# Loop of the first attention: value products strip by strip between the sets of scores, five sets of weights in a ring, ends of blocks shared with ACT and POOL

## The chip, the cores and the metric

The kernel runs on one core of a Trainium2 chip. The metric is the device time of one execution in microseconds, the median of several runs. The engines are TensorE (PE in the profile, its weight loads PEld), VectorE (DVE), ScalarE (ACT), GpSimd (POOL) and SyncE (SP, which starts most DMAs).

## What is computed

Four residual layers stand one behind the other on x (2048 tokens of 128 numbers): a windowed attention, routed experts, a second attention, and experts again. Only the first is changed. Cut to what matters it is:

```python
x = x + _L0_attn_ref(_layernorm(x), Wq, Wk, Wv, Wo)      # 16 heads of 8, window 128
q, k, v = _l2norm(proj(Wq)), _l2norm(proj(Wk)), proj(Wv)
attn = einsum('bhqd,bhkd->bhqk', q, k)
bias = where((rel < 0) | (rel >= 128), -1e30, -abs(rel) * slopes)
out = softmax(attn + bias) @ v
x + einsum('btd,ed->bte', out, Wo)
```

The next layer needs a layer norm of the result, and logits for its router (the argmax of a product with `router_w`).

## The kernel before, in words

Each engine has its own program, written out by hand in its final order. The order on one engine is the order of the code, and semaphores tie the engines together (`w.wait_ge(name, value)` ahead of an instruction, `.then_inc` behind it). A wait holds up everything behind it on its engine.

Keys are cut into 64 strips of 32 keys. A strip is seen by at most 160 queries. Heads are handled four at a time (four heads in the four row groups of TensorE), so a strip has four cells, one for each value of `g`. Three strips make a batch, whose 12 products of scores are laid out as four cells of three strips, 480 columns each. A **set** `u` is three such cells: 9 score products (TensorE, L374) into three banks of PSUM. There are 30 sets; the last two are small. The stages of a set:

- `scores(u)`, TensorE: the nine products. Two halves of six PSUM banks take turns (`wait_turn`), so a set may start when the turn before the last one has been emptied.
- `biased(u)`, DVE L517: adds the position bias and the mask, from PSUM to the buffer of weights in SBUF, 1440 columns.
- `weights(u)`, ACT L659: the exponential, in place.
- `pv(b)`, TensorE L396: value products and row sums of batch `b`, from the weights, accumulated in PSUM banks 6 and 7, one for each block of 256 queries (`out_bank`). A strip of 160 columns is eight products, four with values and four with ones. Each product leaves two records in the trace.

A block `k` of 256 queries ends with strip 8k+11. Then ACT copies the bank out (`out(k)`, L665), DVE transposes the sums, inverts them, transposes back (L525, L527, L530) and multiplies (L535): `normed(k)`. TensorE makes the output product (`output(k)`, L407), DVE adds it to x (L540) and to the router's logits (L542): `finished(k)`. Statistics follow on DVE (`stats(k)`, L548 and L551), and POOL turns them into the normed rows of the next layer, four tiles of 128 tokens at a time (`norm(g)`, L705 to L719). After `norm(3)` POOL sends the rows off to their experts (L1001).

The tokens are projected in four blocks of 512. Blocks 1 to 3 are finished inside the loop, behind sets 1, 7 and 13 (the table `SERVED`): `serve(b)` on TensorE (`expand`, L317, and `values`, L307, 64 small products) into three of the six banks that the sets use. These also take a turn. DVE empties two of the banks into queries and keys (`normal(b)`, L458 and L462). The third holds values, and is copied into `VB` head by head in four copies: two on DVE (L470), two on ACT (L620). POOL then makes the masked keys of the block (`keys(b)`, four instructions, L691), and widens the norms of the next (`wide(b)`, L684). The turn behind a serve is free when `qn`, `vbv` and `vba` have counted these copies; the set that needs it is number 3, 9 or 15.

Two lines set how TensorE's order interleaves: `ahead(b)`, the last set made before batch `b` (L222), and `output_before(k)`, the batch ahead of which `output(k)` stands (L227). DVE and ACT follow the same functions. SP starts a load of 2816 KB (the experts' weights `gu`, L1604) when 20 sets of scores have been made.

Of the kernel before, what the change touches and what calls it, by code (L numbers as in the profile page):

```python
# [190 lines left out]


# [77 lines left out]
def attention0_tensor(e, w, S, m):  # L270
# [107 lines left out]
    def pv(b):  # L378
        w.wait_ge("exp", set_of(4 * b + 3) + 1)
        for i, s in enumerate(strips_of(b)):  # L380
            q, end = max(0, 32 * (s - 4)), 32 * (s + 1)
            w.wait_ge("vba", 2 * (s // 16) + 2)
            w.wait_ge("vbv", 2 * (s // 16) + 2)
            while q < end:
                k = q // 256
                stop = min(end, 256 * (k + 1))
                first = s == 8 * k
                if k >= 2:
                    w.wait_ge("evo", k - 1)
                if k >= 3:  # L390
                    w.wait_ge("x1", 2 * (k - 2))
                for half, lhs in ((0, None), (1, m.ones4)):
                    for g in range(4):
                        x = (4 * b + g) % 12
                        c = 480 * x + 160 * i + q - 32 * (s - 4)
                        t = e.matmul(out_bank(m, k)[32 * g:32 * g + 32, 256 * half + q % 256:256 * half + q % 256 + stop - q],  # L396
                                     m.VB[:, s, g, :] if half == 0 else lhs, m.P[:, c:c + stop - q],
                                     start=first and half == 0, stop=True, skip_group_check=True)
                q = stop
# [11 lines left out]
    made = 0  # L411
    for b in range(NB):
        while made <= ahead(b):
            scores(made)
            if made in SERVED:
                serve(SERVED[made])
            made += 1
# [8 lines left out]
def attention0_vector(e, w, S, m):  # L426
# [79 lines left out]
    def biased(u):  # L506
# [4 lines left out]
        if x >= 10:  # L511
            w.wait_ge("pv", (x - 10) // 4 + 1)
# [1233 lines left out]
```

## Time and profile before

| what | value |
|---|---|
| median of 3 runs | 462.58 us (460.22 to 468.33) |
| the profiled execution's own time | 462.66 us |
| its span, first to last instruction | 460.9 us |
| loop of the first attention | 43.07 us to about 140.3 us |
| TensorE busy over the span | 380.2 us (83%) |
| DVE, ACT, POOL busy over the span | 261.1, 163.3, 141.0 us |
| mean granted TensorE clock | 0.888 of full speed |

The span is what the profiler sees between the first and the last instruction. The execution's own time is 1.8 us more. Busy shares are means over a kernel of very different stages. For a change inside one stage the stage's own waits count, and whether its end lies on the chain of work that ended last.

### The profile page before, as it was taken

What the parts mean: (1) busy time and instruction counts of PE and PEld (TensorE: products, weight loads), DVE (VectorE), ACT (ScalarE), POOL (GpSimd) and SP (SyncE); (2) the same over time, 40 slices, a digit from 0 to 9 for tenths busy, and PEclk for the clock granted to TensorE, in tenths of its full rate; (3) what the DMA queues carried; (4) which work ended last, traced back from release to release, by engine and by line L of the source; (5) the groups of instructions that cost most, each with busy time, mean ns of one, the idle gap of its engine ahead of it and who ended that gap; (6) DMA issues with size and microseconds to landing.
All of it is one profiled execution on the core that took longest, in us unless ns stands there. A gap on an engine that the chain in (4) does not pass through costs nothing.

```text
span 460.9 us, 12653 instructions
## 1 busy us (share of the span) xinstructions
PE 380.2 (83%) x5430; PEld 285.8 (62%) x5430; DVE 261.1 (57%) x708; ACT 163.3 (35%) x294; POOL 141.0 (31%) x191
## 2 busy tenths in 40 slices
PE   2889999887976706999913679999988998899997
PEld 1677888776856704777711336766765786566665
DVE  7336868876876001444429268776766689633332
ACT  1345547354541303333313222433332304333331
POOL 4012533441428772444425201112112200222221
PEclk9797899999995556999985578999998998899999
DMA  8970200006004112111130000000000000000000
GB/s 239 182 196 1 83 4 4 3 6 253 4 3 146 34 54 72 48 55 47 32 108 0 1 0 4 1 3 3 1 4 4 3 0 2 0 2 23 23 24 23
DMA packets 16199, 19.54 MB, mean 42 GB/s; under 512 B 1376, under 2 KB 14432, under 8 KB 15568
## 3 DMA queue, kind: packets, MB, share of 16 engines
q1 hardware_dynamic: 14896, 16.17, 13.1%
q0 software_dynamic: 1248, 2.57, 1.8%
q8 instruction: 43, 0.70, 0.7%
q14 instruction: 12, 0.10, 0.1%
HBM read 13.60 MB, written 5.13 MB: 41 GB/s over the span
## 4 chain that ended last, share of the span: by engine, by line
PE 64%; DVE 17%; POOL 6%; issue 5%; ACT 3%; DMA 3%; POOLq 0%; SPq 0%; DVEq 0%
PE ps L396 6%; PE ps L1228 4%; PE ps L1310 4%; PE ps L1197 4%; PE ps L374 4%; PE ps L795 3%; POOL xs L1001 3%; PE ps L778 3%; PE ps L779 3%; PE ps L1212 3%; DVE RP L517 3%; PE ps L1237 3%; PE ps L1289 3%; PE ps L1294 2%; PE ps L317 2%
## 5 line engine op out<-in xcount | busy, mean ns | idle before, releaser
L517 DVE TENSOR_TENSOR RP<-ps,RC 128x1440 f32<-128x1440 f32 (+2 forms) x30 | 46.5, 1573 | 8.0 <-PE ps L374 7.9
L659 ACT ACTIVATE RP<-RP 128x1440 f32<-128x1440 f32 (+2 forms) x30 | 40.2, 1340 | 30.1 <-DVE RP L517 30.1
L1562 POOL TENSOR_TENSOR RA<-RA,sm 128x512 f32<-128x512 f32 x18 | 18.8, 1047 | 89.5 <-DVE sm L1404 89.5
L1568 POOL TENSOR_TENSOR RP<-RP 128x512 f32<-128x512 f32 x16 | 16.7, 1042 | 73.4 <-DVE RP L1435 73.4
L396 PE MATMUL ps<-RP,RA 128*32 128x160 f32 (+4 forms) x736 | 33.1, 259 | 4.4 <-DVE LGS L542 3.1
L396 PE MATMUL ps<-RP,con 128*32 128x160 f32 (+4 forms) x736 | 33.0, 256 | 2.7 <-issue 2.7
L691 POOL TENSOR_SCALAR RA<-sm,con 128x512 f32<-128x512 f32 x13 | 20.4, 1587 | 43.4 <-DVE sm L462 43.4
L1009 POOL DMA_INDIRECT ys<-RP x23 | 22.0, 958 | 37.1 <-ACT RP L973 28.1
L374 PE MATMUL ps<-RC,RA 32*128 32x160 f32 x512 | 31.2, 320 | 0.9 <-DVE RA L470 0.6
L884 DVE TENSOR_TENSOR RP<-RP,ps 128x352 f32<-128x352 f32 x23 | 12.0, 521 | 30.5 <-ACT RP L967 30.5
L374 PEld LDWEIGHTS ps<-RC,RA 32*128 32x128 f32 x512 | 25.3, 191 | 5.1 <-issue 2.9
L1527 ACT ACTIVATE RA<-RA 128x512 f32<-128x512 f32 x18 | 11.3, 629 | 46.0 <-DVE RA L1397 46.0
L396 PEld LDWEIGHTS ps<-RP,RA 128*32 128x32 f32 x736 | 19.2, 110 | 9.1 <-DVE LGS L542 3.8
L1310 PE MATMUL ps<-RD,RP 128*128 128x128 f32 (+1 forms) x160 | 23.6, 285 | 0.5 <-DVE X L1442 0.5
L396 PEld LDWEIGHTS ps<-RP,con 128*32 128x32 f32 x736 | 21.7, 110 | 3.3 <-issue 3.0
L1237 PEld LDWEIGHTS ps<-RC,RA 128*32 128x32 f32 x576 | 14.0, 113 | 13.2 <-issue 9.9
L771 PE MATMUL ps<-con,RP 128*128 128x128 f32 x23 | 6.8, 297 | 18.4 <-DMA RP<-xs 17.9
L1310 PEld LDWEIGHTS ps<-RD,RP 128*128 128x128 f32 (+1 forms) x160 | 20.3, 190 | 2.6 <-issue 0.6
L1228 PE MATMUL ps<-RD,XNT 128*128 128x512 f32 x36 | 21.4, 677 | 0.0
L795 PE MATMUL ps<-RB,RP 128*128 x138 | 19.3, 276 | 0.6 <-ACT RP L973 0.6
L1289 PE MATMUL ps<-RD,XNT 128*128 128x512 f32 x32 | 19.6, 698 | 0.0
L1549 ACT ACTIVATE RP<-ps 128x512 f32<-128x512 f32 x16 | 9.6, 597 | 28.3 <-PE ps L1293 28.2
(245 smaller groups left out, 864.9 us busy)
## 6 DMA issues: line engine op xcount, KB each, us to landing
RA<-in_gu SPq DMA_DIRECT2D x1, 2816.0 KB, 10.2
RB<-in_dw SPq DMA_DIRECT2D x1, 1536.0 KB, 21.2
xs<-zero SPq DMA_DIRECT2D x1, 1483.5 KB, 15.9
RP<-xs SPq DMA_DIRECT2D x5, 258.0 KB, 2.7
RC<-in_tz SPq DMA_DIRECT2D x1, 1120.0 KB, 5.6
X<-in_x SPq DMA_DIRECT2D x4, 256.0 KB, 5.0
XN<-ys SPq DMA_DIRECT2D x4, 256.0 KB, 3.6
out<-X SPq DMA_DIRECT2D x3, 256.0 KB, 2.3
```

The source lines that it names most:

```text
L374: t = e.matmul(PS[turn_banks("set", u) + x % 3][:, 160 * i:160 * i + 160], m.KB[r, s, :, :], m.QT[r, 32 * s:32 * s + 160], start=True, sto ...
L396: t = e.matmul(out_bank(m, k)[32 * g:32 * g + 32, 256 * half + q % 256:256 * half + q % 256 + stop - q], m.VB[:, s, g, :] if half == 0 els ...
L517: e.tensor_tensor(out.rearrange("p k (i c) -> p k i c", i=n), bank.rearrange("p k (i c) -> p k i c", i=n), bias.unsqueeze(2).to_broadcast( ...
L659: e.activation(v, v, ACT.Exp).then_inc(S["exp"], 1)
L691: e.tensor_scalar(m.KB[:, 16 * b:16 * b + 16, h, :], m.KN.rearrange("p (t k) -> p t k", k=32), m.hmask[:, h:h + 1], None, ALU.mult).then_i ...
L795: t = e.matmul(PS[7][:, 0:128], m.HT[n % 2][:, 128 * k:128 * k + 128], m.DW[:, bass.ds(regs[n], 1), k, :], start=k == 0, stop=k == 2)
L1009: e.indirect_dma_start(out=m.ys, out_offset=bass.IndirectOffsetOnAxis(ap=m.ID[:, n:n + 1], axis=0), in_=m.Y[n % 4], in_offset=None).then_i ...
L1228: e.matmul(PS[5], m.XNT[:, a:a + 128], m.A, start=True, stop=True).then_inc(S["s1"], 1)
L1237: t = e.matmul(PS[6][32 * j:32 * j + 32, 128 * k:128 * k + hi - lo], m.AT[c % 4][:, 32 * h:32 * h + 32], m.TZ[:, h, lo + 6:hi + 6], start= ...
L1289: e.matmul(PS[c % 2], xt, m.W3[:, 0:512], start=True, stop=True)
L1310: t = e.matmul(PS[6][:, 0:128], m.HT2[c % 2][0:K, 128 * k:128 * k + 128], m.D3[0:K, k, :], start=k == 0, stop=k == 4)
L1562: e.tensor_tensor(heads32(m.AT[c % 4]), heads32(m.D1[c % 4]), over(m.R1_[c % 4], 32), ALU.mult).then_inc(S["at1"], 1)
```

## The change

- **Order on TensorE.** Batches of three strips are given up for single strips. After set `u` the strips up to `added_by(u)` follow, two or three of them, and nothing between sets 0, 1 and 2. Before set 3 is made there are no value products, as before. `output(k)` stands before strip 8k+22 for k up to 5.
- **Ring of weights.** Five buffers of 1440 columns in place of four (`XN`, which holds the normed tokens before the loop, lends the fifth), and the bias of set `u` waits for the strips that read set `u-5`.
- **Copies of values.** For blocks 1 to 3 DVE's two copies go to ACT, so ACT makes four: two after `weights(u)` and two after `weights(u+1)`.
- **Ends of blocks.** ACT's `out(k)` now goes ahead of the exponential of the set after which the last strip stands. DVE's multiply (L535) goes to POOL as `divided(k)` for k up to 6. DVE's two additions in `finished` become one of 272 columns, since x and the logits now lie side by side (136 columns for each tile of tokens).
- **Order on POOL.** The divisions stand at fixed places among `wide`, `keys` and `norm`.

```diff
-        self.P = RP[:, 0:5760]
+        self.sets = [RP[:, 1440 * k:1440 * k + 1440] for k in range(4)] + [XN[:, 0:1440]]
...
+    def cell(self, x, a, n):
+
+        return self.sets[x // 3 % 5][:, 480 * (x % 3) + a:480 * (x % 3) + a + n]
+
+    def cells(self, u, k, n):
+
+        return self.sets[u % 5][:, 0:480 * k].rearrange("p (k z) -> p k z", k=k)[:, :, 0:n]
...
-def ahead(b):
-
-    return min(NSET - 1, set_of(4 * b + 3) + 2)
+def needed(s):
+
+    return set_of(4 * (s // 3) + 3)
+
+
+def added_by(u):
+
+    return NSTRIP if u == NSET - 1 else max(0, min(NSTRIP, (9 * (u - 2) + 2) // 4))
+
+
+def last_strip(k):
+
+    return min(8 * k + 11, NSTRIP - 1)
+
+
+def set_before(s):
+
+    return next(u for u in range(NSET) if added_by(u) > s)
 
 
 def output_before(k):
 
-    return last_batch(k + 1) + 1 if k < 7 else NB
+    return last_strip(k + 1) + 3 if k < 6 else NSTRIP
...
-            w.wait_ge("vba", 2 * k + 2)
-            w.wait_ge("vbv", 2 * k + 2)
+            values_made(w, k)
...
+def values_made(w, b):
+    w.wait_ge("vbv", 2)
+    w.wait_ge("vba", 4 * b + 2)
...
+    def pv(s):
+        q, end = max(0, 32 * (s - 4)), 32 * (s + 1)
+        w.wait_ge("exp", needed(s) + 1)
+        values_made(w, s // 16)
+        while q < end:
+            k = q // 256
+            stop = min(end, 256 * (k + 1))
+            first = s == 8 * k
+            if k >= 2:
+                w.wait_ge("evo", k - 1)
+            if k >= 3:
+                w.wait_ge("x1", k - 2)
+            for half in range(2):
+                for g in range(4):
+                    weights = m.cell(4 * (s // 3) + g, 160 * (s % 3) + q - 32 * (s - 4), stop - q)
+                    at = 256 * half + q % 256
+                    t = e.matmul(out_bank(m, k)[32 * g:32 * g + 32, at:at + stop - q],
+                                 m.ones4 if half else m.VB[:, s, g, :], weights,
+                                 start=first and half == 0, stop=True, skip_group_check=True)
+            q = stop
         t.then_inc(S["pv"], 1)
...
+    done = 0
+    for u in range(NSET):
+        scores(u)
+        if u in SERVED:
+            serve(SERVED[u])
+        while done < added_by(u):
+            for k in range(6):
+                if output_before(k) == done:
+                    output(k)
+            pv(done)
+            done += 1
...
-        if x >= 10:
-            w.wait_ge("pv", (x - 10) // 4 + 1)
+        if u == 4:
+            w.wait_ge("tp0", 4)
+        if u >= 5:
+            w.wait_ge("pv", min(NSTRIP, 3 * ((x - 13) // 4) + 3))
...
+        if k:
+            w.wait_ge("otn", k)
         e.transpose(m.RT, m.RS.rearrange("p (j h) -> p j h", h=4).unsqueeze(3).to_broadcast([128, 8, 4, 8])
                     ).then_inc(S["dn"], 1)
-        w.wait_ge("dn", 3 * k + 3)
-        if k >= 2:
-            w.wait_ge("mwo", k - 1)
-        e.tensor_tensor(m.OTN[k % 2], ev[:, 0:256], m.RT, ALU.mult).then_inc(S["otn"], 1)
+        if k == 7:
+            divided(e, w, S, m, 7)
...
     def finished(k):
-        v = out_bank(m, k + 1)[:, 0:272].rearrange("p (z d) -> p z d", z=2)
         w.wait_ge("mwo", k + 1)
-        e.tensor_tensor(X[:, 2 * k:2 * k + 2, :], v[:, :, 0:128], X[:, 2 * k:2 * k + 2, :], ALU.add).then_inc(S["x1"], 1)
         w.wait_ge("lx", 4)
-        e.tensor_tensor(m.LGS[:, 16 * k:16 * k + 16].rearrange("p (z x) -> p z x", z=2), v[:, :, 128:136],
-                        m.LX[:, 16 * k:16 * k + 16].rearrange("p (z x) -> p z x", z=2), ALU.add).then_inc(S["x1"], 1)
+        e.tensor_tensor(m.XL[:, 2 * k:2 * k + 2, :], out_bank(m, k + 1)[:, 0:272].rearrange("p (z d) -> p z d", z=2),
+                        m.XL[:, 2 * k:2 * k + 2, :], ALU.add).then_inc(S["x1"], 1)
...
-            values(SERVED[u])
-        for b in range(NB - 1):
-            if ahead(b) == u:
-                for k in range(8):
-                    if output_before(k) == b:
-                        finished(k)
-                        stats(k)
-                for k in ended(b):
-                    normed(k)
+        for k in range(6):
+            if set_before(output_before(k)) == u:
+                finished(k)
+                stats(k)
+        for k in range(7):
+            if min(set_before(last_strip(k)) + 1, NSET - 1) == u:
+                normed(k)
...
+def divided(e, w, S, m, k):
+
+    w.wait_ge("dn", 3 * k + 3)
+    if k >= 2:
+        w.wait_ge("mwo", k - 1)
+    e.tensor_tensor(m.OTN[k % 2], m.EV[k % 2][:, 0:256], m.RT, ALU.mult).then_inc(S["otn"], 1)
...
     for u in range(NSET):
         weights(u)
         if u in SERVED:
-            values(SERVED[u])
-        for b in range(NB - 1):
-            if set_of(4 * b + 3) + 1 == u:
-                for k in ended(b):
-                    out(k)
+            values(SERVED[u], (0, 1))
+        if u - 1 in SERVED:
+            values(SERVED[u - 1], (2, 3))
+        for k in range(7):
+            if set_before(last_strip(k)) - 1 == u:
+                out(k)
     out(7)
...
+    wide(0)
+    keys(0)
+    wide(1)
+    keys(1)
+    wide(2)
+    divided(e, w, S, m, 0)
+    keys(2)
+    wide(3)
+    divided(e, w, S, m, 1)
+    keys(3)
+    divided(e, w, S, m, 2)
+    divided(e, w, S, m, 3)
+    norm(0)
+    divided(e, w, S, m, 4)
+    norm(1)
+    divided(e, w, S, m, 5)
+    divided(e, w, S, m, 6)
+    norm(2)
+    norm(3)
```

How the rows stand now, for ACT just behind the start of the loop (L659 and L678 are the exponentials, L620 and L639 the copies of values). Before:

```order
L659 ACTIVATE RP<-RP 128x1440 [waits s_ad] x2
L620 ACTIVATE RA<-ps 32x64x8 [waits s_mv]
L620 ACTIVATE RA<-ps 32x64x8
L659 ACTIVATE RP<-RP 128x1440 [waits s_ad] x5
L665 ACTIVATE RE<-ps 128x512 [waits s_pv]
L659 ACTIVATE RP<-RP 128x1440 [waits s_ad]
```

Changed:

```order
L678 ACTIVATE RP<-RP 128x1440 [waits s_ad] x2
L639 ACTIVATE RA<-ps 32x64x8 [waits s_mv]
L639 ACTIVATE RA<-ps 32x64x8
L678 ACTIVATE RP<-RP 128x1440 [waits s_ad]
L639 ACTIVATE RA<-ps 32x64x8 x2
L678 ACTIVATE RP<-RP 128x1440 [waits s_ad]
L678 ACTIVATE XN<-XN 128x1440 [waits s_ad]
L678 ACTIVATE RP<-RP 128x1440 [waits s_ad] x3
```

Two copies of values stand ahead of the third exponential and two behind it, where before both stood ahead.

For TensorE ahead of set 9, the first set behind the served block 2 that needs its copies (L374 and L391 are scores, L396 and L411 strips). Before, from set 8 on:

```order
L374 MATMUL ps<-RC,RA 128x160 [waits s_ad]
L374 MATMUL ps<-RC,RA 128x160 x8
L396 MATMUL ps<-RP,RA 32x160 [waits s_exp]
L396 MATMUL ps<-RP,RA 32x160 x3
L396 MATMUL ps<-RP,con 32x160 x4
L396 MATMUL ps<-RP,RA 32x160 x4
L396 MATMUL ps<-RP,con 32x160 x4
L396 MATMUL ps<-RP,RA 32x160 x4
L396 MATMUL ps<-RP,con 32x160 x4
L374 MATMUL ps<-RC,RA 128x160 [waits s_vbv,s_vba,s_qn]
L374 MATMUL ps<-RC,RA 128x160 x8
```

Changed, from the second column group of strip 11 on (set 8 stands four rows further up):

```order
L411 MATMUL ps<-XN,RA 32x128 x3
L411 MATMUL ps<-RP,RA 32x128
L411 MATMUL ps<-XN,con 32x128 x3
L411 MATMUL ps<-RP,con 32x128
L411 MATMUL ps<-RP,RA 32x160 [waits s_exp]
L411 MATMUL ps<-RP,RA 32x160 x3
L411 MATMUL ps<-RP,con 32x160 x4
L411 MATMUL ps<-RP,RA 32x160 x4
L411 MATMUL ps<-RP,con 32x160 x4
L391 MATMUL ps<-RC,RA 128x160 [waits s_vba,s_qn]
L391 MATMUL ps<-RC,RA 128x160 x8
```

Set 9 waits for the copies of values in both. Between sets 8 and 9 stand strips 12, 13 and 14 before, and strips 11, 12 and 13 now. `qn` and `vba` are now all it waits for, since DVE copies no values of this block.

For POOL, from the widened norms of block 1 to the first layer norm (L684 and L704 widen, L691 and L711 make keys, L588 divides). Before:

```order
L684 COPY RC<-sm 128x512 [waits s_rnx,s_rn]
L684 COPY RC<-sm 128x512
L691 TENSOR_SCALAR RA<-sm,con 128x16x32 [waits s_qn]
L691 TENSOR_SCALAR RA<-sm,con 128x16x32 x3
L684 COPY RC<-sm 128x512 [waits s_rnx,s_rn]
L684 COPY RC<-sm 128x512
L691 TENSOR_SCALAR RA<-sm,con 128x16x32 [waits s_qn]
L691 TENSOR_SCALAR RA<-sm,con 128x16x32 x3
L705 TENSOR_SCALAR sd<-mv 128x4 [waits s_bn1]
L707 TENSOR_SCALAR rs<-sd 128x4 [waits s_np]
```

Changed:

```order
L704 COPY RC<-sm 128x512 [waits s_rnx,s_rn]
L704 COPY RC<-sm 128x512
L588 TENSOR_TENSOR RE<-RE,sm 128x256 [waits s_dn]
L711 TENSOR_SCALAR RA<-sm,con 128x16x32 [waits s_qn]
L711 TENSOR_SCALAR RA<-sm,con 128x16x32 x3
L704 COPY RC<-sm 128x512 [waits s_rnx,s_rn]
L704 COPY RC<-sm 128x512
L588 TENSOR_TENSOR RE<-RE,sm 128x256 [waits s_dn]
L711 TENSOR_SCALAR RA<-sm,con 128x16x32 [waits s_qn]
L711 TENSOR_SCALAR RA<-sm,con 128x16x32 x3
L588 TENSOR_TENSOR RE<-RE,sm 128x256 [waits s_mwo,s_dn] x2
L721 TENSOR_SCALAR sd<-mv 128x4 [waits s_bn1]
```

The keys of block 2 now stand behind `divided(0)`, which waits for DVE's `normed(0)`.

## Rows read from the trace of the kernel before

**Rows 1.** Windows: length; PE, PEld, DVE, ACT, POOL busy; clock; DMA share; GB/s.
```profile
43.00:140.30 97.30, 85.95 (x2448) 73.36 (x2448) 75.79 (x120) 49.30 (x47) 35.67 (x66) 0.96 0.12 43
89.98:130.29 40.31, 34.28 (x954) 28.68 (x948) 32.87 (x52) 20.89 (x18) 15.02 (x38) 1.00 0.20 75
```

**Rows 2.** Waits of TensorE in the loop: engine, line, releaser, total, times, longest.
```profile
PE ps L396 <- issue: 3.6, 3, 2.3
PE ps L396 <- DVE LGS L542: 3.1, 2, 1.9
```

**Rows 3.** Groups by line and shape, 43 to 152 us: busy and mean ns, idle before.
```profile
L517 DVE TENSOR_TENSOR RP<-ps,RC 128x1440 f32<-128x1440 f32 x28 | 45.5, 1651 | 7.7 <-PE ps L374 7.6
L659 ACT ACTIVATE RP<-RP 128x1440 f32<-128x1440 f32 x28 | 39.3, 1403 | 28.5 <-DVE RP L517 28.5
...
L548 DVE BATCH_NORM_STATS2 st<-X 128x6 f32<-128x128 f32 x16 | 3.9, 285 | 0.0
...
L525 DVE STREAM_TRANSPOSE RE<-RE 128x256 f32<-128x256 f32 x8 | 3.6, 446 | 9.6 <-ACT RE L665 9.6
...
L535 DVE TENSOR_TENSOR RE<-RE,sm 128x256 f32<-128x256 f32 x8 | 3.4, 425 | 0.3
L540 DVE TENSOR_TENSOR X<-ps,X 128x256 f32<-128x256 f32 x8 | 3.3, 414 | 0.3 <-PE ps L407 0.3
L527 DVE RECIPROCAL sm<-RE 128x32 f32<-128x32 f32 x8 | 2.8, 353 | 0.3
```

**Rows 4.** Timeline around the first served set: start, duration, engine, line, idle before.
```profile
51.43 1.09 PE L374 MATMUL ps<-RC,RA 32*128 32x160 f32 x18
53.08 1.09 PE L374 MATMUL ps<-RC,RA 32*128 32x160 f32 x18 [0.56 <-DVE RA L470]
...
51.54 1.20 ACT L620 ACTIVATE RA<-ps 32x512 f32<-32x512 f32 x2 [2.16 <-PE ps L307]
...
51.54 1.39 DVE L470 COPY RA<-ps 32x512 f32<-32x512 f32 x2 [0.62 <-PE ps L307]
```

**Rows 5.** Chain that ended last: start, duration, engine, line, instructions.
```profile
63.44 2.05 PE ps L317 x16
...
71.74 1.02 PE ps L374 x18
...
84.97 1.19 PE ps L307 x80
...
88.98 1.83 PE ps L374 x36
...
102.95 0.66 PE ps L407 x4
...
110.36 2.33 issue
...
130.36 0.48 PE ps L374 x6
```

**Rows 6.** Timeline of TensorE between two sets of scores, at full clock.
```profile
103.55 0.48 PE L396 MATMUL ps<-RP,RA 128*32 128x160 f32 x8
...
105.31 1.09 PE L374 MATMUL ps<-RC,RA 32*128 32x160 f32 x18
```

**Rows 7.** Timeline of POOL: masked keys of one block, and the start of norm(2).
```profile
86.64 6.19 POOL L691 TENSOR_SCALAR RA<-sm,con 128x512 f32<-128x512 f32 x4 [13.02 <-DVE sm L462]
...
136.51 0.23 POOL L705 TENSOR_SCALAR sd<-mv 128x4 f32<-128x4 f32 x1 [8.72 <-DVE mv L551]
```

**Rows 8.** The page's costliest groups: the nearest product on POOL.
```profile
L1562 POOL TENSOR_TENSOR RA<-RA,sm 128x512 f32<-128x512 f32 x18 | 18.8, 1047 | 89.5 <-DVE sm L1404 89.5
```

**Rows 9.** The same windows: one idle, and two stretches at the lower clock.
```profile
32.00:33.00 1.00, 0.00 (x0) 0.00 (x0) 0.00 (x0) 0.00 (x0) 0.00 (x0) 1.00 0.39 143
36.80:40.10 3.30, 3.30 (x7) 1.30 (x5) 2.24 (x4) 1.60 (x4) 1.04 (x2) 0.50 0.00 0
43.20:50.40 7.20, 7.03 (x75) 6.41 (x79) 5.35 (x8) 4.13 (x4) 0.00 (x0) 0.53 0.01 2
```

More of the change, by code:

```diff
@@ L376, in scores @@
         t.then_inc(S["sc"], 1)
[L378 to L387, printed above, removed]
-                if k >= 2:
[L389 to L399, printed above, removed]
+    def pv(s):
[18 more added lines that the diff above has]
+            q = stop
         t.then_inc(S["pv"], 1)
@@ L409, in output @@
         t.then_inc(S["mwo"], 1)
[L411 to L417, printed above, removed]
-        for k in range(8):
-            if output_before(k) == b:
-                output(k)
-        pv(b)
+    done = 0
[9 more added lines that the diff above has]
+            done += 1
     output(6)
@@ L462, in normal, with values @@
         e.tensor_tensor(m.KN, bank[1], m.QK[b][:, 512:1024], ALU.mult).then_inc(S["qn"], 1)
-    def values(b):
-        bank = finish_banks(m, b)[2]
-        w.wait_ge("mv", b + 1)
+    def values():
+        w.wait_ge("mv", 1)
         w.wait_ge("zvb", 2)
@@ L476, in logits_in @@
         w.wait_ge("sq", b + 1)
-        e.tensor_tensor(m.LX[:, 32 * b:32 * b + 32].rearrange("p (c x) -> p c x", x=8),
-                        PS[b % 2][:, 0:32].rearrange("p (c x) -> p c x", x=8), over(m.sd0[:, f], 8),
+        e.tensor_tensor(m.LGS[:, 4 * b:4 * b + 4, :], PS[b % 2][:, 0:32].rearrange("p (c x) -> p c x", x=8), over(m.sd0[:, f], 8),
                         ALU.mult).then_inc(S["lx"], 1)
@@ L495, in attention0_vector @@
                         ALU.mult).then_inc(S["kbv"], 1)
-    values(0)
+    values()
     roots(2)
@@ L510, in biased @@
         w.wait_ge("ldb", 16)
[L511 to L512 removed]
+        if u == 4:
+            w.wait_ge("tp0", 4)
+        if u >= 5:
+            w.wait_ge("pv", min(NSTRIP, 3 * ((x - 13) // 4) + 3))
         at = 512 * turn_banks("set", u)
         bank = m.PSA[:, at:at + 512 * k].rearrange("p (k z) -> p k z", k=k)[:, :, 0:160 * n]
[L515 removed]
+        out = m.cells(u, k, 160 * n)
         bias = m.BIAS[:, 160 * (x % 4):160 * (x % 4) + 160 * k].rearrange("p (k c) -> p k c", k=k)
@@ L612, in roots, with values @@
         e.activation(m.RN[:, 128 * b:128 * b + 128], PS[4][:, 0:128], ACT.Sqrt).then_inc(S["nrm"], 1)
-    def values(b):
+    def values(b, heads):
         bank = finish_banks(m, b)[2]
@@ L617, in values @@
         w.wait_ge("zvb", 2)
-        for h in range(2, 4):
+        for h in heads:
             r = slice(32 * h, 32 * h + 32)
@@ L646, in attention0_scalar @@
     roots(2)
-    values(0)
+    values(0, (2, 3))
     projected(3, 0)
@@ L695, in attention0_gpsimd @@
     e.memset(m.RA[:, 10240:16384], 0.0).then_inc(S["zvb"], 1)
-    for b in range(4):
-        wide(b)
-        keys(b)
     def norm(g):
@@ L720, in norm @@
                             ALU.subtract, ALU.mult).then_inc(S["xn1"], 1)
-    for g in range(4):
-        norm(g)
+    wide(0)
[17 more added lines that the diff above has]
+    norm(3)
 GROUPS = (NTS + 3) // 4
@@ L920, in experts0_vector @@
     for g in range(2):
-        f = slice(512 * g, 512 * g + 512)
+        f = slice(4 * g, 4 * g + 4)
         w.wait_ge(f"gat{g}", 16)
-        e.tensor_tensor(m.X[:, f], m.X[:, f], m.XN[:, f], ALU.add).then_inc(S["x2"], 1)
+        e.tensor_tensor(m.Xv[:, f, :], m.Xv[:, f, :], m.XNv[:, f, :], ALU.add).then_inc(S["x2"], 1)
     for c in range(8):
@@ L1011, in experts0_gpsimd @@
     for g in range(2, 4):
-        f = slice(512 * g, 512 * g + 512)
+        f = slice(4 * g, 4 * g + 4)
         w.wait_ge(f"gat{g}", 16)
-        e.tensor_tensor(m.X[:, f], m.X[:, f], m.XN[:, f], ALU.add).then_inc(S["x2p"], 1)
+        e.tensor_tensor(m.Xv[:, f, :], m.Xv[:, f, :], m.XNv[:, f, :], ALU.add).then_inc(S["x2p"], 1)
     for d in range(16):
```

35 lines of the change are left out of this document (13 added, 22 removed).

## The prediction, made before the changed kernel ran

> **What bounds the kernel now.** I read the windows first. From its first score product to its last output product the loop takes 97.3 us, in which TensorE is busy 85.95 us and DVE 75.79 us [rows 1]. TensorE is the bound, with DVE close behind, so TensorE's idle time is what a new order can win. The reader should see in the second row that half of the loop (sets 15 to 27) has 40.31 us with TensorE busy 34.28 us: some 6 us are to be had there. The waits say where they went: 3.6 us put down to nothing that the profile shows, most of it one stop of 2.33 us at 110.36 us, and 3.1 us for `finished` on DVE [rows 2, 5]. That stop falls into the load of `gu`. Then I read the timelines around the three served blocks, since the change moves copies of values there, and last the end of the loop, because POOL's `norm(2)` starts at 136.51 us [rows 7] and what follows (two norms, then the rows sent to the experts) is a chain on POOL. A loop that ends later moves everything behind it by the same amount.
>
> Prices at full clock: a set of scores 1.02 us, three strips and the change to the next set 105.31 - 103.55 = 1.76 us [rows 5, 6]. I split the 1.76 into 0.55 for a strip and 0.1 to 0.14 for the turn from scores to strips and back. An output product takes 0.66 us, and a served block 2.05 + 1.19 us, a tenth of it overlapped: 3.15 us [rows 5]. Bias 1.65 us, exponential 1.40 us, two transposes and an inversion 1.3 us with their gaps; `finished` is 0.41 us, its statistics 0.7 us (two of 285 ns and two short ones) [rows 3]. Two copies of values on ACT are 1.20 us [rows 4]. A handoff between engines costs about 0.1 us.
>
> **Part 1, the copies of values: a new wait at three sets.** The turn behind a served block is free when all its copies are made. Before, both of ACT's stood ahead of the next exponential: set 3 waited for DVE's copies and started at 53.08 us [rows 4]. Now two of ACT's four stand behind `weights(u+1)`, which needs `biased(u+1)`, which needs the scores of set u+1. So set u+2 starts no earlier than the end of set u+1 + bias + exponential + two copies = 1.65 + 1.40 + 1.20 + three handoffs of about 0.1 = 4.5 us. What TensorE has in between is what hides it.
>
> - Set 3: nothing stands between sets 2 and 3. Set 2 ends at 51.43 + 1.09 = 52.5 us, so set 3 starts at 57.05 us instead of 53.08 us: **+4.0 us**. All of TensorE's queue stands behind it, and nothing on DVE's or ACT's is late enough to take it up.
> - Set 9: from 57.05 us to the end of set 7 stand sets 3 to 7 and strips 0 to 8, about 9.0 us: 66.05 us. `serve(2)` (3.15 us), strips 9 and 10, set 8: 71.3 us. Plus 4.5 us: set 9 starts at 75.85 us, before at 71.74 us [rows 5], and strip 14, done by then before, is still to do. In between stand only strips 11 to 13, so TensorE idles 2.9 us. That the served block no longer stops for the bias of set 6 (1 us ahead of 63.44 us) is in this sum.
> - Set 15: from set 9 on come sets 9 to 12, nine strips, an output, then set 13. Here POOL comes in: the keys of block 2 stand behind `divided(0)`, hence behind `normed(0)` after the bias of set 9. That ends 3.1 us after set 9 starts and 1.35 us more for two transposes and an inversion. A division on POOL is half as wide as the product of 1047 ns [rows 8], so 0.55 us, and the keys take 6.19 us [rows 7]. Ready at 86.9 us, they hold set 13 for 0.9 us. Then `wide(3)` holds `serve(3)` for another 0.4 us. Set 13 ends at 87.15 us, serve 3.15 us and 0.4, strips 23 and 24, set 14: 93.0 us. Plus 4.5 us: set 15 starts at 97.5 us with all strips up to 26 done. Before, sets 14 and 15 take 1.83 us from 88.98 us [rows 5], so set 15 starts at 89.9 us, at the same place in the work. **In all +7.6 us** up to here.
>
> What DVE gains from three times 1.39 us less of copies [rows 4] hides nothing on TensorE: set 3 and its like wait for ACT now.
>
> **Part 2, strips between sets.** From set 15 to the start of set 28 TensorE has, now as before, 13 sets (13.3 us), four outputs (2.65 us), and 29 strips (16.0 us; before 30, strip 56 too). With 13 changes of 0.14 (1.8 us) that is 33.7 us. DVE has 13 biases (21.5 us), four `finished` with statistics (4.4 us), four `normed` without the multiply (5.2 us): 31 us, less than TensorE. Each exponential is needed two sets later, 4.8 us after its scores, and takes 3.2 us: hidden. The bias waits for the ring of five only for strips of the turn before: hidden. `finished(2)` is late for strip 40 by 0.8 us (it comes after the bias of set 20, and two strips and an output are all that stand in between); the others come a set earlier. Sum 34.5 us against 40.4 us: **-5.9 us**. The stop in the load of `gu` is the unknown here. The load still starts when 20 sets are made, and TensorE again runs its products through it. It can cost 0 to 2.33 us [rows 5]. I take 1.0 us: the whole stop again, less the 0.8 us wait at strip 40 and the small waits for bias around it, which it would swallow.
>
> **Part 3, the end of the loop.** Before, set 28 starts at 130.36 us and `norm(2)` at 136.51 us, 6.2 us later [rows 5, 7]. Now: set 28 0.34, strips 56 to 58 1.8, set 29 0.1, strips 59 to 61 1.65, output 0.66 and handoff 0.1; then on DVE `finished(5)` 0.42, statistics 0.66, `normed(6)` 1.3; then POOL's `divided(6)`, which stands ahead of `norm(2)`, 0.55 and two handoffs: 7.9 us. **+1.7 us**, of which 0.55 is strip 56. DVE's router work is done long before the second norm, as now.
>
> **Part 4, the rest.** One addition of 272 columns in place of 0.41 and 0.16 us is some 0.1 us on DVE each, hidden. The wider rows of x and the fifth buffer add no instruction. DVE's multiply is 425 ns [rows 3]; moving seven of eight takes 3 us off an engine that isn't the bound, in the sum of part 2.
>
> **The clock.** Set 3's wait is 4.5 us of nothing on TensorE. The rows show an idle microsecond at 32 us under the full clock, and then 3.3 us at 0.50 from 36.8 us [rows 9], the level of 1.2 GHz, with the engine at work again. Not every wait had that: after the stop of 2.33 us and one of 1.9 us none fell. So the cost lies between 0 and half of the 7 us of the other low stretch, at the loop's start, 3.5 us [rows 9]. I take 1.7 us, half of 3.3, at set 3 alone. The Trainium skill (TensorE: Matmul & The Clock Gate, HAM oscillation) says that an engine that idles long enough between bursts starts the next one at half clock; by it the longest wait here pays, which speaks against this change. By the page the sum would be the one with a fall, and without one 1.7 us less.
>
> **The sum.** 7.6 + 1.7 (clock) - 5.9 + 1.0 + 1.7 = +6.1 us. The profiled execution took 462.66 us, which is the median of the runs (462.58) to a tenth. **468.8 us.** A measurement here can tell about 2% (9 us) from no change, so this is called the same.
>
> **Rivals.**
>
> - *The second half wins more than it is given here.* The floor of part 2 is sets, strips and outputs alone, 32.0 us, and the stop in the load may vanish, and the clock may stay up: -2.5 - 1.0 - 1.7 gives 463.6 us; if the waits at sets 9 and 15 are also half hidden, because some strip of the second half is made there at a time that was lost before, 3 us less, 460 to 461 us. For it: TensorE stood still 6 us here before and DVE has spare time. Against: changes from scores to strips cost 0.1 us before too.
> - *The clock falls at all three waits* (slower). The waits at sets 3, 9 and 15 are 4.5, 2.9 and 3.4 us. If each brings a low stretch of 3.3 to 7 us, TensorE loses 1.7 to 3.5 us at each place: 3.3 to 8.8 us more than in my sum, 472 to 477 us. It decides from the point at which a wait of 3 us is enough. Against: 2.33 us was not.
> - *The new waits do not form* (faster). If the waits at sets 3, 9 and 15 weren't there, the 7.6 us and the 1.7 us for the clock would go from the sum, 459.5 us, and with the first rival's 3.5 us it would be 456 us. The order of ACT's rows speaks plainly against it: two copies stand behind the third exponential.
> - *POOL is later still.* If `divided` between `norm(0)` and `norm(1)` stood in the way of outputs 4 or 5, up to one norm (7 us). By my dates `norm(1)` ends near 132 us and `divided(5)` is needed at 136 us, 4 us of room. 474 us.
>
> **Chances.** My forecast with the clock one way or the other, 464 to 472: 0.55. First rival, 459 to 464: 0.24. Clock at all waits, 472 to 477: 0.12. No waits, under 459.5: 0.05. POOL: 0.04. The range 460 to 474 leaves out the last three in part, about 0.2. Faster by over 2% (under 453.3) 0.03; slower by over 2% (over 471.8) 0.17; the rest, 0.80, within.
>
> **What would show it.** In the changed trace: set 3 starting 4.5 us after set 2, waiting for ACT's copies; idle time ahead of sets 9 and 15 of 2 to 4 us with the same releaser, and little idle time of TensorE from set 15 to set 28, in about 35 us; `norm(2)` starting near 142.6 us. The prediction is wrong if set 3 starts within 2 us of set 2, if the second half takes under 32 or over 38 us, or if a low clock stands behind set 9 or 15.

## The result, and the profile after

The changed kernel takes 472.62 us (median of 4 runs, 472.15 to 477.68) against 462.15 us (4 runs, 460.22 to 468.33): 1.027 times the time, with an interval of 1.017 to 1.036. It is slower, by more than I forecast; whether by more than 2% the interval leaves open. Its profiled execution took 472.76 us with a span of 470.9 us, 10.0 us more than the span before. A run over 1.5% above its kernel's fastest is called slow and left out of the ratios below; the profiles of e4_divide_dve and e9_gu_late are of slow runs, and so are four of the six runs of e5_strips_ring.

The stretch that the change touches is best measured inside one execution, from the first set of scores to the start of `norm(2)` on POOL. The windows of this loop before (columns as in [rows 1]):

```profile
43.07:136.51 93.44, 83.98 (x2440) 71.90 (x2440) 73.03 (x110) 48.65 (x45) 32.95 (x53) 0.96 0.12 44
```

and of the changed kernel, the loop first and then three stretches in it:

```profile
40.79:148.24 107.45, 91.64 (x2441) 76.14 (x2441) 66.92 (x93) 52.78 (x52) 37.75 (x60) 0.90 0.11 39
54.99:61.40 6.41, 6.41 (x108) 5.47 (x112) 3.32 (x2) 1.40 (x1) 1.19 (x3) 0.51 0.01 4
78.30:81.60 3.30, 3.30 (x45) 2.36 (x45) 2.81 (x4) 1.40 (x1) 0.17 (x1) 0.51 0.02 5
102.30:105.70 3.40, 3.40 (x66) 2.38 (x60) 1.66 (x1) 0.99 (x2) 0.00 (x0) 0.50 0.02 5
```

The loop grew from 93.44 to 107.45 us, **14.0 us**. The span grew by 4.0 us less than that: the first set started 2.3 us earlier in this execution (40.79 against 43.07 us), and from `norm(2)` to the end it took 1.7 us less. That start moves from execution to execution, though the program ahead of it is the same (38.75 to 48.65 us in the profiles below; the latest start, in e4_divide_dve, had a granted clock of 0.50 from 35 us to its first set and beyond). Times of one kernel spread over 8 to 15 us, and this start is a part of it. So the experiments below are read by the loop.

TensorE is busy 7.7 us more with the same work, and the clock says why: 0.90 of full speed on average in place of 0.96. The three stretches at 0.50 to 0.51 (1.2 GHz), counted from where TensorE is at work, are 6.4, 3.3 and 3.4 us long. The waits of TensorE in the loop, which answer to [rows 2]:

```profile
PE ps L391 <- ACT RA L639: 10.3, 3, 4.5
PE ps L411 <- issue: 3.0, 2, 1.6
PE ps L411 <- DVE X L555: 0.3, 1, 0.3
```

The waits for `finished` on DVE shrank from 3.1 to 0.3 us, as the order was made to do. In their place stand three waits for ACT's copies of values (L639), 10.3 us in all. (A wait of 2.0 us for POOL's `divided(6)` ends at 148.20 us, as `norm(2)` starts; it isn't ahead of it on the chain.) The timeline at the first of the three waits for ACT, TensorE and then ACT, answers to [rows 4]:

```profile
49.22 1.28 PE L391 MATMUL ps<-RC,RA 32*128 32x160 f32 x18
54.99 1.98 PE L391 MATMUL ps<-RC,RA 32*128 32x160 f32 x18 [4.50 <-ACT RA L639]
...
52.22 1.40 ACT L678 ACTIVATE RP<-RP 128x1440 f32<-128x1440 f32 x1 [1.69 <-DVE RP L532]
53.65 1.20 ACT L639 ACTIVATE RA<-ps 32x512 f32<-32x512 f32 x2
```

Set 3 (54.99 us) stood still for 4.5 us behind set 2, while DVE added the bias of set 2 and ACT did its exponential and then the last two copies. It then took 1.98 us instead of 1.09: half clock. The chain that ended last (start, duration, piece) goes through all of this, and answers to [rows 5]:

```profile
49.29 1.22 PE ps L391 x18
50.53 1.67 DVE RP L532
52.22 1.40 ACT RP L678
53.65 0.59 ACT RA L639
...
54.99 1.98 PE ps L391 x18
...
76.59 0.60 ACT RA L639
...
77.32 1.09 PE ps L391 x18
...
94.61 1.35 issue
...
101.83 1.59 PE ps L391 x18
...
123.56 1.64 issue
...
139.73 0.48 PE ps L391 x6
...
147.42 0.72 POOL RE L588
...
148.24 0.24 POOL sd L721
```

Set 9 starts at 77.32 us and set 15 at 101.83 us, both straight behind copies of values. POOL (as [rows 7]) shows the keys of block 2 behind `divided(0)`:

```profile
81.43 0.72 POOL L588 TENSOR_TENSOR RE<-RE,sm 128x256 f32<-128x256 f32 x1 [25.24 <-DVE sm L547]
82.13 6.19 POOL L711 TENSOR_SCALAR RA<-sm,con 128x512 f32<-128x512 f32 x4
```

They are ready at 88.3 us, and set 13 came at 89.3 us without a wait for them. The groups for `divided` and for the merged addition, columns as in [rows 3]:

```profile
L588 POOL TENSOR_TENSOR RE<-RE,sm 128x256 f32<-128x256 f32 x7 | 5.1, 734 | 57.0 <-DVE sm L547 57.0
...
L555 DVE TENSOR_TENSOR X<-ps,X 128x272 f32<-128x272 f32 x8 | 3.4, 429 | 2.3 <-PE ps L422 2.3
```

A division took 734 ns, not the 0.55 us I had from half of [rows 8], and not the 425 ns it took on DVE.

### The profile page after: what moved, and what is told of

It reads as the page before. It is cut to its first block, busy times and chain, and to the rows that moved or that the text cites. A ratio compares the mean times of both kernels' runs of the same rounds, so it can differ in the third digit from the quotient of the medians.

```text
span 470.9 us, 12657 instructions
## 1 busy us (share of the span) xinstructions
PE 384.7 (82%) x5430; PEld 287.3 (61%) x5430; DVE 253.5 (54%) x687; ACT 166.7 (35%) x300; POOL 146.2 (31%) x198
## 4 chain that ended last, share of the span: by engine, by line
PE 67%; DVE 15%; POOL 6%; issue 5%; ACT 3%; DMA 3%; POOLq 0%; SPq 0%; DVEq 0%
PE ps L411 7%; PE ps L391 7%; PE ps L1261 4%; PE ps L1343 4%; PE ps L1230 3%; PE ps L828 3%; PE ps L811 3%; PE ps L812 3%; POOL xs L1034 3%; PE ps L1245 3%; PE ps L1270 3%; PE ps L1322 3%; PE ps L1327 2%; PE ps L1298 2%; PE ps L334 2%
## 5 line engine op out<-in xcount | busy, mean ns | idle before, releaser
L532 DVE TENSOR_TENSOR RP<-ps,RC 128x1440 f32<-128x1440 f32 (+1 forms) x24 | 38.5, 1608 | 26.0 <-PE ps L391 26.0
L391 PE MATMUL ps<-RC,RA 32*128 32x160 f32 x512 | 36.0, 345 | 10.7 <-ACT RA L639 10.3
L678 ACT ACTIVATE RP<-RP 128x1440 f32<-128x1440 f32 (+1 forms) x24 | 32.9, 1370 | 29.4 <-DVE RP L532 29.4
L391 PEld LDWEIGHTS ps<-RC,RA 32*128 32x128 f32 x512 | 28.3, 210 | 16.5 <-issue 13.9
L411 PE MATMUL ps<-RP,RA 128*32 128x160 f32 (+4 forms) x594 | 34.6, 277 | 1.7 <-issue 1.3
L411 PE MATMUL ps<-RP,con 128*32 128x160 f32 (+4 forms) x594 | 34.0, 272 | 0.0
L711 POOL TENSOR_SCALAR RA<-sm,con 128x512 f32<-128x512 f32 x13 | 20.4, 1586 | 22.5 <-DVE sm L477 22.5
L1560 ACT ACTIVATE RA<-RA 128x512 f32<-128x512 f32 x18 | 11.3, 629 | 44.5 <-DVE RA L1430 44.5
L588 POOL TENSOR_TENSOR RE<-RE,sm 128x256 f32<-128x256 f32 x7 | 5.1, 734 | 57.0 <-DVE sm L547 57.0
L411 PEld LDWEIGHTS ps<-RP,con 128*32 128x32 f32 x594 | 21.3, 118 | 2.5 <-issue 1.7
L411 PEld LDWEIGHTS ps<-RP,RA 128*32 128x32 f32 x594 | 18.5, 116 | 6.9 <-issue 5.4
L1261 PE MATMUL ps<-RD,XNT 128*128 128x512 f32 x36 | 21.1, 669 | 0.0
```

The source lines that it names most:

```text
L391: t = e.matmul(PS[turn_banks("set", u) + x % 3][:, 160 * i:160 * i + 160], m.KB[r, s, :, :], m.QT[r, 32 * s:32 * s + 160], start=True, sto ...
L411: t = e.matmul(out_bank(m, k)[32 * g:32 * g + 32, at:at + stop - q], m.ones4 if half else m.VB[:, s, g, :], weights, start=first and half ...
L532: e.tensor_tensor(out.rearrange("p k (i c) -> p k i c", i=n), bank.rearrange("p k (i c) -> p k i c", i=n), bias.unsqueeze(2).to_broadcast( ...
L678: e.activation(v, v, ACT.Exp).then_inc(S["exp"], 1)
L711: e.tensor_scalar(m.KB[:, 16 * b:16 * b + 16, h, :], m.KN.rearrange("p (t k) -> p t k", k=32), m.hmask[:, h:h + 1], None, ALU.mult).then_i ...
L1261: e.matmul(PS[5], m.XNT[:, a:a + 128], m.A, start=True, stop=True).then_inc(S["s1"], 1)
```

## The experiments

All times of the loop below are from the first set of scores to the start of `norm(2)`, read in one profiled execution each; "clock lost" is the loop's length times one minus its mean granted clock, which is known to two digits, so to about 0.5 us. Ratios are against the kernel before, run on the same chip.

| kernel | loop us | clock lost us | time, ratio (interval) |
|---|---|---|---|
| before | 93.4 | 3.7 | 1 |
| changed | 107.5 | 10.7 | 1.027 (1.017 to 1.036) |
| e1_copies_back | 90.9 | 3.6 | 0.984 (0.977 to 0.991) |
| e3_copies_alone | 110.6 | 10.0 | 1.034 (1.023 to 1.045) |
| e6_fill_waits | 101.5 | 3.0 | 1.015 (1.003 to 1.028) |
| e4_divide_dve | 106.7 | 12.8 | 1.025 (1.015 to 1.034) |
| e2_four_at_once | 96.1 | 6.7 | 1.000 (0.994 to 1.006) |
| e5_strips_ring | 88.6 | 3.5 | 461.39 against 466.61 us, no interval |
| e10_ring_of_four | 92.1 | 3.7 | 0.999 (0.994 to 1.004) |
| e7_two_divide_dve | 88.3 | 3.5 | 0.985 (0.977 to 0.994) |
| e9_gu_late | 89.0 | 4.4 | 0.989 (0.981 to 0.996) |
| e11_strips_gu_late | 89.1 | 3.6 | 0.983 (0.978 to 0.989) |

**Theory A:** the copies of values behind the next exponential cost the time, by their waits and by the clock behind each wait. **Theory B:** the strips between sets, or the divisions on POOL, cost it.

**e1_copies_back.** The changed kernel without the move of the copies:

```diff
-    w.wait_ge("vbv", 2)
-    w.wait_ge("vba", 4 * b + 2)
+    w.wait_ge("vbv", 2 * b + 2)
+    w.wait_ge("vba", 2 * b + 2)
...                                    # DVE, behind normal(b)
+            values(SERVED[u])
...                                    # ACT
-            values(SERVED[u], (0, 1))
-        if u - 1 in SERVED:
-            values(SERVED[u - 1], (2, 3))
+            values(SERVED[u], (2, 3))
```

> The changed kernel with the copies of values as before: for blocks 1 to 3 two on DVE behind normal(b), two on ACT right behind weights(u); strips, ring of five, divisions on POOL and the merged addition stay. Theory A (the copies behind the next exponential hold TensorE at sets 3, 9 and 15, 10.3 us in the changed trace, and each wait is followed by a low stretch of the clock, 6.5 + 3.3 + 3.3 us at half speed, 6.5 us lost): all of it goes, about 16 us, 456 to 458 us, faster than before; no wait of over 1 us at these sets, no low clock after set 2. Theory B (the strips between sets and the divisions on POOL cost the time, by more turns on TensorE and a later end): it stays near 470 us.

Measured: 0.984, and a loop of 90.9 us, 16.5 us less than the changed kernel's. The windows of the loop and of the stretch behind the first served block, and two rows of TensorE's waits:

```profile
38.75:129.66 90.91, 85.62 (x2441) 71.73 (x2441) 70.67 (x99) 49.41 (x46) 37.67 (x59) 0.96 0.12 46
47.00:62.00 15.00, 14.43 (x458) 12.32 (x449) 12.59 (x11) 9.89 (x9) 7.04 (x6) 1.00 0.19 65
```

```profile
PE ps L411 <- issue: 2.1, 2, 1.6
...
PE ps L391 <- DVE RA L485: 0.5, 1, 0.5
```

The clock is at 1.00 from 47 to 62 us, and set 3 waits 0.5 us for DVE. Theory A gave 16 us and got 16.5; 0.984 of 462.15 us is 454.8 us, a little under its 456 to 458. What is left of the change is then 2.5 us faster than before.

**e3_copies_alone.** The kernel before with only the copies moved:

```diff
-            values(SERVED[u])
+            values(SERVED[u], (0, 1))
+        if u - 1 in SERVED:
+            values(SERVED[u - 1], (2, 3))
```

with the same thresholds of `vbv` and `vba` as in the changed kernel, and no copies on DVE inside the loop.

> The kernel before with that one part of the change: for blocks 1 to 3 ACT makes all four copies of values, two behind weights(u), two behind weights(u+1). Theory A: waits of 4 us at set 3, about 2.7 us at set 9 and, since sets 14 and 15 stand side by side here, 4 us or more at set 15, plus low clock behind them, 5 to 7 us: 474 to 479 us. Theory B: no more than the longest wait less what DVE gains, 462 to 466 us.

Measured: 1.034, a loop of 110.6 us, 17.2 us more than before. The medians are 482.62 us against 466.29 us, and 1.034 of 462.15 us is 477.9 us, in the 474 to 479 us that theory A gave. TensorE's timeline at set 3 and in the load of `gu`, a window behind the second, and its waits:

```profile
61.35 1.75 PE L374 MATMUL ps<-RC,RA 32*128 32x160 f32 x18 [4.47 <-issue]
...
133.04 0.31 PE L396 MATMUL ps<-RP,con 128*32 128x128 f32 x4 [2.07 <-issue]
...
133.70:136.60 2.90, 2.90 (x42) 2.35 (x37) 1.26 (x4) 1.89 (x2) 0.00 (x0) 0.50 0.03 6
```

```profile
PE ps L374 <- ACT RA L619: 8.3, 2, 4.5
PE ps L374 <- issue: 4.5, 1, 4.5
```

Set 3 again stands still for 4.5 us. The profile puts this one down to no releaser, but it is the same place, and the other two (8.3 us) are put down to ACT's copies. The low clock stands behind all three waits, and behind a fourth place: the stop of 2.07 us in the load of `gu`, where the kernel before stopped for 2.33 us and kept full clock. That fourth stretch is about 3.4 us long and costs half of it, 1.7 us. So the price of the copies is 17.2 us with batches, or 15.5 us without the fourth stretch, against 16.5 us with strips: about the same, and little of it depends on the rest of the change.

**e6_fill_waits.** The changed kernel, with products that nobody needs ahead of sets 3, 9 and 15. They write the bank that the set then starts anew:

```diff
+FILL = {3: 5, 9: 3, 15: 4}
...
     def scores(u):
+        if u - 2 in SERVED:
+            w.wait_ge("qn", 2 * SERVED[u - 2] + 2)
+            for _ in range(FILL[u]):
+                e.matmul(PS[turn_banks("set", u)], m.wqk[:, 0:128], m.XNT[:, 0:512], start=True, stop=True)
         wait_turn(w, "set", u)
```

> The changed kernel with 5, 3 and 4 products of 128x512 more on TensorE ahead of sets 3, 9 and 15, into the bank that the set is going to write (it starts it anew, so nothing of them is kept); they only fill the waits. Theory A with the clock as half of the cost: the granted clock stays at full speed behind the three waits and sets 3, 9 and 15 start no later than before: 6 us less than the changed kernel, 466 to 467 us. Rival (the clock falls anyway, or its fall is hidden by DVE and ACT): 472 us or, if the added products come out longer than the waits, more.

Measured: 1.015 (469.1 us by that ratio, 2 us above what I expected), a loop of 101.5 us, 6.0 us less. The first filling on TensorE, and the windows of the loop and of the stretches behind the three fillings:

```profile
53.53 4.56 PE L382 MATMUL ps<-XNT,wqk 128*128 128x512 f32 x10
58.12 1.09 PE L396 MATMUL ps<-RC,RA 32*128 32x160 f32 x18
```

```profile
44.09:145.54 101.45, 96.88 (x2465) 76.35 (x2465) 66.69 (x93) 52.90 (x52) 37.80 (x60) 0.97 0.11 41
58.00:65.00 7.00, 6.96 (x181) 5.75 (x183) 4.88 (x3) 2.87 (x3) 1.48 (x3) 1.00 0.02 6
78.00:82.00 4.00, 4.00 (x78) 2.81 (x80) 2.26 (x3) 0.60 (x1) 0.00 (x0) 1.00 0.00 0
101.00:105.00 4.00, 4.00 (x94) 2.92 (x96) 1.78 (x2) 1.33 (x3) 0.00 (x0) 1.00 0.01 4
```

The set behind the filling comes 4.5 us after the end of set 2, as without it, but takes 1.09 us, and the clock stays at 1.00 behind all three. One of this kernel's four executions took 930.59 us, an outlier that I leave out and can't explain. So the clock is at least 6 us of the 16.5 (by "clock lost" 7.7), and the waits, 10.3 us in the changed trace, are the rest.

**e4_divide_dve.** The changed kernel with `divided(k)` called in `normed(k)` for every k, none on POOL.

```diff
-        if k:
-            w.wait_ge("otn", k)
...
-        if k == 7:
-            divided(e, w, S, m, 7)
+        divided(e, w, S, m, k)
```

> The changed kernel with the seven divisions back on DVE (right behind the second transpose) and out of POOL's order. Theory A: only the wait for the keys of block 2 and 0.8 us at the end of the loop go: 470 to 472 us. Theory B: a large part of the 10 us goes, 462 to 466 us.

Measured: 1.025, as slow as the changed kernel (473.7 us by that ratio, 2 us above theory A's range). The loop is 106.7 us with 2 us more of clock lost. TensorE's waits, and windows from its starts of sets 3, 9 and 15:

```profile
PE ps L391 <- ACT RA L636: 10.2, 3, 4.5
...
63.59:71.30 7.71, 7.71 (x119) 6.18 (x122) 3.31 (x2) 2.68 (x2) 0.72 (x2) 0.50 0.02 5
86.72:90.72 4.00, 4.00 (x108) 3.37 (x112) 2.79 (x4) 1.17 (x1) 0.45 (x1) 1.00 0.01 4
109.38:116.00 6.62, 6.62 (x92) 5.14 (x96) 2.05 (x2) 1.89 (x2) 0.00 (x0) 0.50 0.01 2
```

The three waits are untouched (4.5, 2.4 and 3.3 us). Theory B falls for POOL as the cause of the loss: clock lost left aside, the divisions are worth about 3 us of the loop (93.9 against 96.7 us), not 14. The clock behind the waits did not repeat: 7.7 and 6.6 us at 0.50 from sets 3 and 15 on, and none behind set 9, whose wait of 2.38 us was followed by full clock here, while 2.51 us was followed by half clock in the changed kernel.

**e2_four_at_once.** The changed kernel with all four copies on ACT, right behind `weights(u)`:

```diff
-            values(SERVED[u], (0, 1))
-        if u - 1 in SERVED:
-            values(SERVED[u - 1], (2, 3))
+            values(SERVED[u], (0, 1, 2, 3))
```

> The changed kernel with all four copies of values on ACT, but all right behind weights(u). Theory A (it is the exponential between the copies that costs, not that ACT makes them): set 3 waits for 2.4 us of copies in place of set 2's bias, exponential and two copies; sets 9 and 15 have their strips to cover it. From the first set of scores to norm(2) 91.5 to 93.5 us, 0.985 to 1.0 of the kernel before. Rival (four copies on ACT delay the exponentials and so the strips): over 97 us.

Measured: 1.000, a loop of 96.1 us, 2.6 us above the range I expected. TensorE's timeline at set 3, and the windows of its wait and of a stretch behind it:

```profile
52.48 1.09 PE L391 MATMUL ps<-RC,RA 32*128 32x160 f32 x18
55.16 1.76 PE L391 MATMUL ps<-RC,RA 32*128 32x160 f32 x18 [1.59 <-ACT RA L639]
...
57.65 1.98 PE L391 MATMUL ps<-RC,RA 32*128 32x160 f32 x18
```

```profile
53.56:55.16 1.60, 0.01 (x3) 0.03 (x1) 1.53 (x1) 1.40 (x3) 1.60 (x2) 1.00 0.98 376
57.00:60.00 3.00, 3.00 (x62) 2.50 (x62) 1.93 (x2) 1.35 (x1) 1.99 (x3) 0.50 0.01 3
```

The wait is 1.59 us, as reckoned (2.4 us of copies less the set between). But the clock was low from 55.4 to 62.3 us even so. 11.3 of the 16.5 us go by this one change of place, so it is the exponential between the copies that costs most; ACT making four copies costs the rest, 5.2 us, of which 3.1 us is clock.

**e5_strips_ring.** e1_copies_back and e4_divide_dve in one: strips, ring of five, order of block ends, merged addition.

> The kernel with the copies of values back on DVE (as in e1_copies_back), and also the divisions back on DVE: of the change, the strips between sets, the ring of five, the order of block ends and the merged addition are left. Read from the first set of scores to the start of norm(2), which was 93.4 us before, 107.5 us in the changed kernel and 90.9 us with the copies back. Theory A (the divisions are off TensorE's path except for the keys of block 2 and one division ahead of norm(2)): 90 to 91.5 us, 0.978 to 0.987 of the kernel before. Theory B (DVE is nearly as loaded as TensorE, so seven multiplies more on it make sets and the late finished(k) later): 93 us or more, no faster than before.

Measured: a loop of 88.6 us, better than with the divisions on POOL (90.9 us). The times are 461.39 us (median of 6 runs) against 466.61 us, without an interval, so that e5_strips_ring is faster than the kernel before is read from the loop and not from the time. TensorE's waits:

```profile
PE ps L411 <- issue: 1.2, 1, 1.2
PE ps L411 <- DVE X L553: 1.0, 2, 0.8
```

DVE takes the seven multiplies at a price of 0.7 us: TensorE waits 1.0 us for `finished` where it waited 0.3 us in e1_copies_back. The divisions on POOL are a small loss, 2.3 us, not a gain.

**e10_ring_of_four.** e5_strips_ring with the ring of before:

```diff
-        self.sets = [RP[:, 1440 * k:1440 * k + 1440] for k in range(4)] + [XN[:, 0:1440]]
+        self.sets = [RP[:, 1440 * k:1440 * k + 1440] for k in range(4)]
...
-        if u >= 5:
-            w.wait_ge("pv", min(NSTRIP, 3 * ((x - 13) // 4) + 3))
+        if u >= 4:
+            w.wait_ge("pv", min(NSTRIP, 3 * ((x - 10) // 4) + 3))
```

> e5_strips_ring (copies and divisions back on DVE, strips between sets) with four buffers of weights in place of five, so the bias of set u waits for the strips that read set u-4, which stand two or three strips behind the scores of set u. From the first set of scores to norm(2), 88.6 us with five. If the bias, 1.2 us late at most turns, still ends before TensorE wants its turn of banks (it has two groups of strips and a set in between, 3.4 us against 2.9): 88.5 to 90.5 us. Rival (the exponential comes too late for its strips and DVE, at 31 of 34 us, can't take the delay up): 92 us or more.

Measured: 0.999, a loop of 92.1 us, 3.5 us more. TensorE's waits:

```profile
PE ps L411 <- DVE X L551: 2.7, 2, 1.5
...
PE ps L334 <- DVE RP L531: 1.0, 2, 0.8
```

`finished` is late again, 2.7 us in all. The bias now waits for strips (1.11 us ahead of the one at 57.60 us, where with five buffers it waited 0.6 us for the scores), and that delay is passed on to what stands behind it on DVE. I had expected it covered: a miss, and the rival's 92 us is what came. Without the fifth buffer the strips give 1.4 us in the loop, and no change that can be measured in the time.

**e7_two_divide_dve.** e1_copies_back with divisions 0 and 6 on DVE (`if k in (0, 6, 7)`), and out of POOL's order.

> e1_copies_back with divided(0) and divided(6) on DVE, the other five on POOL. Theory A: the keys of block 2 start behind normal(2) instead of behind normed(0), so nothing holds set 13, and norm(2) starts right behind the statistics of block 5, 2 us earlier: 88.5 to 89.5 us from the first set of scores to norm(2). Rival: the waits on POOL were covered (the keys come in time once TensorE keeps its pace or POOL's norm(2) is followed by a wait for the last statistics), and the time stays at 90 to 91 us.

Measured: 0.985, a loop of 88.3 us, 2.7 us less than e1_copies_back. That is about what e5_strips_ring has with all seven on DVE. 2.0 of the 2.7 us lie between set 28 and `norm(2)`: 8.6 us in e1_copies_back (121.09 to 129.66 us), 6.6 us here (123.77 to 130.35 us). `divided(6)` cost more than its own 0.72 us there, since it waited for `normed(6)`, which `norm(2)` doesn't need. Block 2's keys were worth 0.3 us (set 13 to the start of `serve(3)`: 1.33 against 1.02 us).

**e9_gu_late.** e7_two_divide_dve, with one line of SP changed:

```diff
-    w.wait_ge("sc", 20)
+    w.wait_ge("sc", NSET)
```

> e7_two_divide_dve with the load of gu started when all 30 sets of scores are made, not 20. If the stop of 1 to 2.3 us of TensorE in the middle of that load (1.64 us in the changed kernel, 2.33 us before) is the load's doing, TensorE has no stop of over 1 us between sets 19 and 28, and the loop is 0.5 to 2 us shorter; the load then ends by 135 us, long before its first use near 170 us. Rival: the stop belongs to the place in the program, and stands again between sets 20 and 23.

Measured: 0.989, a loop of 89.0 us with 0.9 us more clock lost. The only stop of over 0.4 us that the chain puts down to nothing is one of 1.21 us behind the third served block. Between sets 19 and 28 there is none. But in e7_two_divide_dve the stop in the load was 0.42 us already, so there was nothing to win, and e5_strips_ring, with the load in its old place, had none either. So whether the load causes the stops of 1.64 and 2.33 us stays open.

**e11_strips_gu_late.** e5_strips_ring with that same line.

> e5_strips_ring with the load of gu started after the last set of scores: the version that these experiments point to. 88 to 89 us from the first set of scores to norm(2) with 3 us of clock lost at its start, no stop of TensorE of over 0.5 us after the third served block; 0.975 to 0.99 of the kernel before.

Measured: 0.983 (0.978 to 0.989), 457.45 us against 464.79 us: faster than both kernels, and level with e1_copies_back and e7_two_divide_dve within the intervals. Its loop is 89.05 us. The load moved back gives nothing in the loop (88.6 us without that). The stop behind the third served block was 1.5 us here, which I hadn't expected.

## Why the prediction was right and wrong

I gave 468.8 us and a range to 474, with 0.80 on no change that can be told. The time is in the range, but the change is slower, clear of the noise, which isn't where I put the weight. That the time lies in the range is luck: the loop grew by 14.0 us where I gave 6.1, which alone would make 476.7 us; the early start and the shorter rest, 4.0 us, brought it back. The waits were right, and the term for the clock was mis-sized; a low clock behind sets 9 and 15 was also the sign by which I had called the prediction wrong. Differences against before, counted from each kernel's first set of scores:

| up to | forecast | measured |
|---|---|---|
| start of set 3 | +4.0 | +4.2 |
| start of set 9 | +4.1 and 1.7 clock = +5.8 | +7.9 |
| start of set 15 | +7.6 and 1.7 = +9.3 | +14.2 |
| start of set 28 | +4.4 | +11.7 |
| start of `norm(2)` | +6.1 | +14.0 |

- **Part 1, the waits.** Right. Set 3 stood still for 4.5 us, set 9 for 2.5 us and set 15 for 3.3 us (4.5, 2.9 and 3.4 forecast), with the releaser named. e1_copies_back took all of it away.
- **The clock: the step that failed.** I took 1.7 us "at set 3 alone", because a wait of 2.33 us and one of 1.9 us had been followed by no fall. All three waits were, and the low stretches are 6.4, 3.3 and 3.4 us: 6.5 us lost in place of 1.7. e6_fill_waits gives back 6.0 us. This was my rival "the clock falls at all three waits", 472 to 477 us, to which I gave 0.12, and 472.6 us is where the time came. The Trainium skill (TensorE: Matmul & The Clock Gate, HAM oscillation) says that a burst behind a long enough idle time starts at half clock. The trace agrees at the waits of 4.5 and 3.3 us; behind those of 2.1 to 2.5 us the traces here show both, half clock in the changed kernel and in e3_copies_alone, full clock in the kernel before and in e4_divide_dve. So "at all three" was one outcome of several, and the 1.7 us too low for the two long waits alone (4.9 us measured).
- **The keys of block 2.** I charged 0.9 and 0.4 us. Nothing was paid: with TensorE later by the clock, the keys came 1.0 us before set 13. In its place came a stop of 1.35 us at 94.61 us behind `serve(3)`, like the one of 0.90 us at that place before, which my sum had not counted.
- **Part 2, the second half.** Forecast -5.9 and +1.0 = -4.9 us; measured -2.5 us, with 1.7 us of it the low clock behind set 15: -4.2 us without. The gain itself is real: `finished` no longer holds TensorE. The stop in the load of `gu` was 1.64 us, within the 0 to 2.33 us given.
- **Part 3, the end.** +1.7 forecast, +2.4 measured. `divided(6)` took 0.72 us and not 0.55, which is 0.2 of the 0.7 us; my terms also add to 7.8 us and not 7.9. The rest I can't place.
- **Rest.** 2.3 us earlier at the start and 1.7 us less behind the loop are in no part of the change's working; the start varies as much from one execution to the next with the front of the program unchanged. About 1.5 us between sets 3 and 15 I can't place.

## What to carry to other kernels

A copy that frees a bank belongs ahead of the next long step on its engine, even where that engine is idle most of the time: what counts is who stands behind the wait, not how busy the engine is. Price a new wait of TensorE with the half clock that may stand behind it, at every place where it occurs, and not once. And where a change has several parts, look at the loser alone: here one of them cost 16.5 us and hid 2.5 us of gain in the others, 4.8 us with the divisions back on DVE too.

## What the runs showed that I had not expected

- A wait of 1.59 us (e2_four_at_once) was followed by some 7 us at half clock, while waits of 2.33 and 1.9 us in the kernel before and one of 2.38 us in e4_divide_dve had none behind them. It stood close behind another low stretch; no other run has a wait of its length there, so whether that matters stays open. The length of one wait doesn't decide it alone.
- Twelve added products of 128x512, 11 us of work that nobody needs, made the loop of the changed kernel 6 us shorter.
- A product of two tiles of 128x256 in SBUF takes 734 ns on POOL and 425 ns on DVE, where 128x512 takes 1047 ns on POOL: half the width was 0.70 of the time.
